# A graph layer with experts: w1 loaded per tile by ScalarE, and stage A's histogram with four one-hot places

### What does this kernel compute?

```
x: 6250 x 256;  src, dst: 206250 edges (sorted by dst, one loop edge per node)
deg_out, deg_in = counts of src and dst, at least 1
m = segment_sum((x * rsqrt(deg_out))[src], dst) * rsqrt(deg_in)
h = m @ W_gc + b_gc + x @ W_res + b_res
logits = h @ Wg + bg;  vals, idx = top_k(logits, 2);  gates = softmax(vals)     # 64 experts
expert e (at most 1024 rows):  gelu(rows @ w1[e] + b1[e]) @ w2[e] + b2[e]        # w1[e]: 256x512, w2[e]: 512x256
y = h + sum over the 2 experts of gate * expert(h)
out = layernorm(x + batchnorm(y) * gamma + beta)
```

### What was edited?

*Expert tiles.* The ring of w1 with eight places and VectorE's copy are gone. ScalarE loads w1 of a tile from DRAM into one of four places (`w1t`), four loads ahead of the loop and then one per tile behind the gelu, for the tile three after the one in layer 1. TensorE's layer 1 waits for that load (`w1_in`). The w_landed wait moves from VectorE's copy to ScalarE's gelu. ScalarE's loop body holds four tiles, not eight, and a tile's word now names the expert of the tile four on. SyncE loads w2 and b2 only, and starts with expert 2 after the second gather of rows, not the fourth; at the end it waits for the last w1 loads.

*Stage A.* The one-hots of the histogram have four places: two where they were, two over `src_i` and `digit_i`, which are read before. VectorE's loops of two groups become loops of four, with single groups at the ends. `count_window` has two Sign passes per tile; the third bound of the check is done by one wide pass per nine tiles (three in all) over the affine result. `hi_w` moves into `edge`, and VectorE computes it and `low_w` before it waits for `window_counted`; the check needs three small instructions more.

```diff
 RING = 8
 AHEAD = 6
+ASTEP = 4
+W1RING = 4
...
-        hist_lo = [part(AW + s * HB1, HB1).bitcast(BF16).rearrange("p (c v t) -> p c v t", v=LO, t=2) for s in range(2)]
-        hist_wide = [part(AW + 2 * HB1 + s * HB2, HB2).bitcast(BF16) for s in range(2)]
+        HB = HB1 + HB2
+        hist_at = [AW, AW + HB, 0, HB]
+        hist_lo = [part(at, HB1).bitcast(BF16).rearrange("p (c v t) -> p c v t", v=LO, t=2) for at in hist_at]
+        hist_wide = [part(at + HB1, HB2).bitcast(BF16) for at in hist_at]
...
-        w1s = part(0, RING * K * H).rearrange("p (s k h) -> p s k h", s=RING, k=K)
+        w1t = part(0, W1RING * K * H).rearrange("p (s k h) -> p s k h", s=W1RING, k=K)
...
             def load_weights(e, s):
-                sp.dma_start(w1s[:, s, :, :], w1[ds(e, 1), :, :].rearrange("e (k p) h -> p (e k) h", p=P)).then_inc(w_in[s], 16)
...
-            sp.wait_ge(xg_in[3], 16)
+            sp.wait_ge(xg_in[1], 16)
...
-                for m in range(3):
-                    count_below(spare[:, m * P:(m + 1) * P], tile, below[:, m, ds(t, 1)], signs[:, 2 + m, ds(t, 1)])
+                for m in range(2):
+                    count_below(spare[:, m * P:(m + 1) * P], tile, below[:, 1 + m, ds(t, 1)], signs[:, 3 + m, ds(t, 1)])
                 nc.scalar.activation(rel_w[:, t, :], tile, ACT.Identity, bias=first_n[:, t:t + 1], scale=float(NB))
+                if t % NTB == NTB - 1 or t == NWT - 1:
+                    c = t // NTB
+                    n = t + 1 - c * NTB
+                    act.drain()
+                    nc.scalar.activation(spare[:, 0:n * P], rel_w[:, c * NTB:t + 1, :].rearrange("p t c -> p (t c)"), ACT.Sign,
+                                         bias=eps_c[:, :], scale=1.0, accum_out=signs[:, 2, c:c + 1])
...
+            def load_w1(s, e):
+                act.dma_start(w1t[:, s % W1RING], w1[ds(e, 1), :, :].rearrange("e (k p) h -> p (e k) h", p=P)).then_inc(w1_in[s % W1RING], 16)
             def gelu(t, s, e):
+                landed = act.to_reg(e + 1)
+                act.wait_ge(tiles_ready, 1)
+                act.wait_ge(w_landed, landed)
...
-            with act.Fori(0, TLOOP // RING) as i:
-                with act.If(i * RING < last + 1):
-                    for s in range(1, RING + 1):
+            with act.Fori(0, TLOOP // ASTEP) as i:
+                with act.If(i * ASTEP < last + 1):
+                    for s in range(1, ASTEP + 1):
...
-                            e = expert_before(t)
+                            code = word(t)
                             turned(t + 1, s + 1)
-                            gelu(t - 1, s - 1, e)
+                            gelu(t - 1, s - 1, act.snap(code & (NEXP - 1)))
+                            load_w1(s + W1RING - 1, act.snap((code >> EB) & (NEXP - 1)))
...
-                pe.wait_ge(w1_ready, t + 1)
+                pe.wait_ge(tiles_ready, 1)
+                pe.wait_ge(w1_in[s % W1RING], i * (16 * RING // W1RING) + (s // W1RING * 16 + 16))
...
+            dve.wait_ge(src_w_in, 16 * NWT)
+            dve.wait_ge(lists_out, 16)
+            dve.tensor_scalar(hi_w, src_w, P.bit_length() - 1, None, ALU.logical_shift_right)
+            dve.drain()
+            dve.scalar_tensor_tensor(low_w, hi_w, float(-P), src_w, ALU.mult, ALU.add)
             dve.wait_ge(window_counted, 1)
-            dve.wait_ge(src_w_in, 16 * NWT)
-            dve.tensor_scalar(hi_w, src_w, P.bit_length() - 1, None, ALU.logical_shift_right)
-            dve.drain()
-            dve.scalar_tensor_tensor(low_w, hi_w, float(-P), src_w, ALU.mult, ALU.add)
             dve.tensor_tensor(rel_w, rel_w, hi_w, ALU.add)
...
-            def stage_w1(t, s, e):
-                ws = dve.snap(e & (RING - 1))
-                landed = dve.to_reg(e + 1)
-                dve.wait_ge(tiles_ready, 1)
-                dve.wait_ge(w_landed, landed)
-                dve.wait_ge(h_done, t + 1)
-                dve.tensor_copy(w1c[s % 2], w1s[:, ds(ws, 1), :, :].rearrange("p s k h -> p (s k) h")).then_inc(w1_ready, 1)
```

More of the change, by code:

```diff
@@ L152, in gnn_kernel @@
         pick = part(A1, 4 * P).rearrange("p (m n) -> p m n", m=4)
-        spare = part(A1 + 4 * P, 3 * P // 2).bitcast(BF16)
+        NTB = -(-NWT // 3)
+        spare = part(A1 + 4 * P, NTB * P // 2).bitcast(BF16)
         A2 = AW - NWT * ROW
@@ L185, in gnn_kernel @@
         T5 = T4 + RING * D
-        w1c = [part(T5 + s * K * H, K * H).rearrange("p (k h) -> p k h", k=K) for s in range(2)]
         b1_s = work[0:NEXP, T5:T5 + H]
@@ L234, in gnn_kernel @@
         held = sb("held", [P, 1])
+        shown = sb("shown", [P, 1])
         general_f = sb("general_f", [1, 1])
@@ L564, in _ @@
                 sp.wait_ge(y_out[s], sent)
+            for s in range(W1RING):
+                loaded = sp.to_reg(((n_tiles + (2 * W1RING - 2 - s)) // W1RING) * 16)
+                sp.wait_ge(tiles_ready, 1)
+                sp.wait_ge(w1_in[s], loaded)
             pairs = ytab[0:2 * N, :].rearrange("(n k) d -> n (k d)", k=2)
@@ L975, in multiply, with feats_step @@
                 last.then_inc(multiplied, 1)
-            def feats_step(b, s, pair=None):
+            def feats_step(b, s, pair=None, at=0):
                 if not isinstance(b, int) or b + 1 < NB:
@@ L1005, in _ @@
             pe.matmul(hist_ps, zeros[:, 0:P], zeros[:, 0:LO], start=True, stop=False, skip_group_check=True)
-            with pe.Fori(0, LEAD) as i:
-                for s in range(2):
-                    count(i * 2 + s, s)
+            for g in range(2 * LEAD):
+                count(g, g % 4)
             pe.wait_ge(weights_in, NW)
@@ L1313, in _ @@
             dve.drain()
+            for s in range(2, 4):
+                dve.memset(hist_wide[s][:, HC * HI:], 0.0)
+            dve.drain()
             dve.wait_ge(rows_counted, 1)
@@ L1324, in count_pairs @@
             def count_pairs(first, end):
-                with dve.Fori(first, end) as i:
-                    for s in range(2):
-                        count(i * 2 + s, s)
+                a, z = first + first % 2, end - end % 2
+                for g in range(2 * first, 2 * a):
+                    count(g, g % 4)
+                if z > a:
+                    with dve.Fori(a // 2, z // 2) as i:
+                        for s in range(4):
+                            count(i * 4 + s, s)
+                for g in range(2 * max(z, a), 2 * end):
+                    count(g, g % 4)
             count_pairs(0, 1)
@@ L1672, in _ @@
                             code = dve.value_load(tile_i[0:1, 0, ds(t, 1)], min_val=0, max_val=((XMAX + 1) << 2 * EB) - 1)
-                            with dve.If(t < last):
-                                stage_w1(t + 1, s + 1, dve.snap((code >> EB) & (NEXP - 1)))
                             result(t - 1, s - 1, dve.snap(code & (RING - 1)))
```

74 lines of the change are left out of this document (39 added, 35 removed).

### What does the profiler show before the change?

One profiled execution on the slowest core, in us unless ns is written; L12 is line 12 of the kernel. 1 busy time (PEld: TensorE's weight loads), 2 busy tenths in 40 slices (PEclk: granted clock), 3 DMA queues, 4 the chain that ended last, 5 costly groups with the idle time before them and its releaser, 6 DMA issues.

```text
span 1653.6 us, 42138 instructions
## 1 busy us (share of the span) xinstructions
PE 1483.0 (90%) x11682; PEld 1253.0 (76%) x11683; DVE 1096.2 (66%) x2604; ACT 697.4 (42%) x1610; POOL 469.6 (28%) x442
## 2 busy tenths in 40 slices
PE   5988858999999999999999997699999999999662
PEld 4866747877777787777777786688888888888562
DVE  6976898787788788788778775344444444444377
ACT  1647765443434344434443442233333333333257
POOL 4356100112112112111111212455555555555100
PEclk9998979999999999999999998799999999999785
DMA  9212110101101101101101022786667856763594
GB/s 295 80 61 60 58 37 10 43 14 39 51 13 38 51 13 38 51 13 38 37 27 38 20 71 71 230 271 224 214 218 247 270 178 226 251 215 97 186 301 151
DMA packets 146095, 188.11 MB, mean 114 GB/s; under 512 B 16117, under 2 KB 114200, under 8 KB 145763
## 3 DMA queue, kind: packets, MB, share of 16 engines
q1 hardware_dynamic: 126034, 150.59, 27.8%
q0 software_dynamic: 18144, 35.99, 6.8%
q10 hardware_dynamic: 1872, 1.02, 0.2%
HBM read 141.42 MB, written 51.21 MB: 116 GB/s over the span
## 4 chain that ended last, share of the span: by engine, by line
PE 76%; DVE 6%; issue 5%; ACT 4%; DMA 2%; another core or an unknown queue 2%; DVEq 2%; SPq 1%; POOL 0%; ACTq 0%; POOLq 0%
PE banks L1070 32%; PE banks L1176 13%; PE banks L1185 12%; PE banks L1058 9%; PE banks L974 4%; DVE work L1282 3%; PE banks L955 2%; PE banks L1162 1%; ACT counts_r L803 1%; PE banks L1089 1%; DMA big<-ytab 1%; SPq L571 1%; DVE stats L1738 1%; PE banks L1079 1%
## 5 line engine op out<-in xcount | busy, mean ns | idle before, releaser
L1070 PE MATMUL banks<-parts_r,counts_r 128*128 128x512 f32 x2401 | 609.0, 401 | 13.6 <-ACT counts_r L803 12.6
L1070 PEld LDWEIGHTS banks<-parts_r,counts_r 128*128 128x128 f32 x2401 | 437.1, 189 | 107.2 <-issue 22.3
L803 ACT CAST counts_r<-banks 128x784 fp32r<-128x784 f32 x392 | 301.8, 816 | 445.1 <-PE banks L1058 426.4
L1282 DVE TENSOR_TENSOR work<-edge,iota_two 128x1024 bf16<-128x1024 bf16 (+1 forms) x784 | 435.9, 622 | 47.5 <-PE banks L1058 36.0
L637 POOL DMA_INDIRECT lists<-entry,slot x98 | 120.1, 1225 | 735.4 <-DVEq L1541 661.3
L1176 PE MATMUL banks<-work 128*128 128x128 f32 x1984 | 250.9, 280 | 11.7 <-ACT work L862 4.1
L1176 PEld LDWEIGHTS banks<-work 128*128 128x128 f32 x1984 | 233.6, 193 | 25.2 <-issue 17.0
L1185 PE MATMUL banks<-big,work 128*128 x992 | 234.7, 380 | 1.5 <-ACT work L873 1.5
L1652 DVE COPY work<-work 128x1024 f32 x125 | 94.7, 757 | 184.9 <-PE banks L1176 101.3
L1058 PEld LDWEIGHTS banks<-work 128*128 128x128 bf16 x3136 | 152.8, 98 | 71.8 <-issue 70.4
L1058 PE MATMUL banks<-work 128*128 128x98 bf16 x3136 | 184.8, 210 | 17.8 <-DVE work L1282 9.0
(11 more groups left out here) (219 smaller groups left out, 1182.6 us busy)
## 6 DMA issues: line engine op xcount, KB each, us to landing
work<-in_L_gnn_w_dram SPq DMA_DIRECT2D x64, 512.0 KB
big<-in_L_gnn_w_dram SPq DMA_DIRECT2D x64, 512.0 KB
ytab<-zeros SPq DMA_DIRECT2D x11, 1024.0 KB
big<-in_L_gnn_b_dram SPq DMA_DIRECT2D x64, 128.0 KB
restab<-big SPq DMA_DIRECT2D x7, 896.0 KB, 4.0
big<-xtab SPq DMA_DIRECT2D x7, 896.0 KB
res_mem<-restab SPq DMA_DIRECT2D x24, 256.0 KB, 2.9
xtab<-pair_mem SPq DMA_DIRECT2D x24, 256.0 KB, 2.2
```

The source lines that it names most:

```text
L803: nc.scalar.copy(counts[h][:, :, i * WB * WN:(i + 1) * WB * WN].rearrange("p b (h w) -> p h b w", h=2), built_ps[i % 2][:, :, 0:WB * WV // ...
L1070: last = pe.matmul(agg_ps[h], counts[h][:, b, :], parts[:, b, :], start=(b == 0), stop=(b == NB - 1))
L1282: return dve.tensor_tensor(hot, digits.rearrange("p (c t) -> p c t", t=2).unsqueeze(2).to_broadcast([P, c, n, 2]), iota_two[:, 0:n, :].uns ...
```

### How fast was the old version?

| | |
|---|---|
| runs | 1649.5 us median of 3 (1649.35 to 1653.19) |
| the profiled execution, its own time | 1655.46 us |
| its span | 1653.6 us |
| TensorE, busy | 1483.0 us (90%) |
| VectorE, busy | 1096.2 us (66%) |
| ScalarE, busy | 697.4 us (42%) |
| GpSimd, busy | 469.6 us (28%) |
| mean granted clock of TensorE | 0.957 |

### Faster or slower?

The kernel now needs 1.4% less time.

| | before | after |
|---|---|---|
| median of the runs, first comparison (4 runs each) | 1649.9 us | 1630.8 us (1627.8 to 1632.0) |
| ratio of the runs, 95% interval | | 0.9863 (0.9836 to 0.989) |
| profiled execution: its time, its span | 1655.5, 1653.6 us | 1630.1, 1628.2 us |
| second comparison, another chip (9 and 5 runs) | 1656.7 us | 1629.7 us, ratio 0.9843 (0.9825 to 0.9862) |

The change makes the kernel 19 us faster in the first comparison and 27 us in the second. The forecast was 1607 us, 43 us less than before; the range (1590 to 1632) holds the result at its very edge, and the gain is about half of the forecast one. (The ratio is not the quotient of the two medians above it; that is 0.9884 and lies in the same interval.) The profiled execution of before lay 5.6 us above its median and that of after did not, so the two profiles differ by 25.4 us, the medians by 19.1.

The account below looks back on a forecast made before the run. TensorE was taken as the bound, held up by VectorE's w1 copy in the tiles and by turn-taking in stage A. 1655.5 - 25 - 18 = 1612.5, less 6 for the median: 1607 us, range 1590 to 1632.

Parts of the forecast that it names:

- Tiles, -25: Expert tiles: without the w1 copy and its wait a tile takes 3.74 us; 25 of 30.2 us taken as gain.
- Transfers, share 0.94: Expert tiles: 1.16 MB a tile at 328 GB/s takes 3.53 us, narrowly under the 3.74 us tile.
- Rival 3: Expert tiles: transfers become the bound, 4.37 us a tile at 265 GB/s, slower at 1678 us; chance 0.06.
- The loop's start, taken as 0: Start of the tile loop: four w1 loads in flight beside list and first gathers, -1 to +3 us, taken as 0.
- Four places, -6: Stage A up to the edge words: VectorE may run four groups ahead, saving 6 of its 8 us idle.
- Sign passes and half the window's excess, -12: Stage A's window: 5.3 us less ScalarE work plus half of 13 us excess, 75.5 to 63.7 us.
- The digits, -1: End of stage A's window: digit instructions of 5.3 us no longer wait for the window; 1 us taken as gain.
- Stage A together: Stage A: 6 + 12 + 1 - 0.8 = 18 us gained from places, sign passes and digits, less added small instructions.
- Rival 2: Stage A gains only 8 us: longer stall at the first window tile, then lower clock; 1617 us, chance 0.14.
- Rival 1: Expert tiles: ScalarE becomes the bound, about 3.95 us a tile, gaining 5 us; 1627 us, chance 0.13.
- The base: Whole kernel: gains subtracted from the profiled 1655.5 us, then 6 us taken off for the median of the runs.
- Signs named ahead: Profile after: tiles at 3.74 us, no copy, DMA share near 0.9, aggregation 18 us earlier, VectorE's wait under 10.

Follow-up runs that it names:

- tiles_only: The full change with stage A's part undone, so only the expert tiles changed against the kernel before: 1632.9 us beside 1653.4, ratio 0.9878.
- tiles_signs: tiles_only plus two sign passes per tile of destinations and the moved digits, with two one-hot places and old loops: 1614.4 us beside 1634.6, ratio 0.9869.
- after_two_places: The full change with the histogram's one-hots back in two places, all else as changed: 1632.5 us beside 1653.4, ratio 0.9878.
- signs_late_gate3: tiles_signs with two of the first four w1 loads issued later and SyncE's burst held until the fourth gather: 1631.1 us beside 1656.7, ratio 0.9849.

### Why was the prediction right, and where it was wrong?

- **Tiles, -25: right.** 25.4 us in tiles_only, 23.2 by the second profile of before. The reading of L1176's 0.35 us behind the copy was the cause, the floor of 3.74 us held, ScalarE's added work hid. In the full change the long tile took 5.3 of it, which no term had.
- **Transfers, share 0.94: right in sign, the full rate mis-sized.** The share was 0.91 at 300 GB/s. But "226/0.69 = 328 GB/s for full engines" took a share for a measure of room: the engines gave 368 GB/s in the same loop. The 375 GB/s of the earlier trace rows had been the better row. The 341 GB/s that the Trainium skill, "DMA: Bandwidth & Descriptors", "Measured", gives for 1 MB loads is under what this case shows as well. Rival 3 was far off, not narrow; as a mechanism it showed only at the loop's start, when the burst of SyncE met late w1 loads (3.71 us).
- **The loop's start, taken as 0, bounds -1 to +3: +1.** The third tile's transpose starts 32.4 us behind the start of the aggregation's last matmul instead of 31.5. The first gather landed 2.5 us later behind 2 MB of w1, and the copy that fell away gave some of that back.
- **Four places, -6: over-sized.** The first gather behind the edge words is issued at 88.0 to 91.0 us in the four profiles with four places and two passes, mean 89.1, and at 90.2 to 95.9 in the six that leave stage A's work as it was, mean 92.0: 2.8 us, not 6, and inside the spread of one kernel.
- **Sign passes and half the window's excess, -12: the step that failed.** The window, measured as for tiles_signs, takes 68.4 to 71.6 us in those four, mean 70.6, and 73.0 to 75.7 in those six, mean 74.3: 3.7 us less, not 12. "Neither engine is full: they take turns" put the blocks' 4.05 us down to the hand-over. (42 blocks start in these 162 us, so the mean is 3.86.) A block with nothing in the way took 3.0 to 3.2 us in before already, TensorE's own work. The mean came from blocks of 4 to 8.5 us. In before six idle stretches of 1.1 to 2.3 us lie among them behind 90 us, most with half clock behind, and they stand where gathers run (busy 16.1 of 22 us with gathers, 22.0 without). The long blocks are there with two sign passes, and with four places too, where the idle time is split into shorter pieces (last section). tiles_signs gained 1.5 us for the 5.3 us of work removed. My low end did name this ("only the 5.3 us of the sign passes stay, or none"), but the range went down to 10 us for stage A only.
- **The digits, -1: under-sized.** The third wide instruction starts 2.7 to 3.2 us behind ScalarE's last affine pass in the four profiles with four places, and 5.4 in before: 2.2 to 2.7 us. With two places it starts 5.8 to 5.9 us behind it, so there they gave nothing.
- **Stage A together.** Those four reach the aggregation at 237.1 to 245.9, mean 240.9, and those six at 245.7 to 253.3, mean 248.6 (timelines): about 8 us for the 18 forecast. How they divide between the places, VectorE's loops of four and the written-out loop isn't shown: after_two_places has the loops without the places and stands at 243.1, tiles_signs and signs_late_gate3 have neither and stand at 247.3 and 249.0.
- **Luck.** Stage A's 8 us lie under the 10 that the range's upper end allowed for it, and the long tile was no term at all. The result is inside the range because that end let the tiles give 8 us only, and they gave 25.
- **Rivals.** Rival 2 had the size (stage A about 8 us) with another cause: it saw the stall at the first window tile, which grew from 0.9 to 2.2 us and not to 8, and not the other pauses beside the gathers. Its 1617 and the 5.3 us of the long tile make 1622, and the two comparisons gave 19 and 27 us less than 1649.5, 1631 and 1623. Rival 1's 1627 is nearest to the result, but its mechanism isn't there.
- **The base.** I subtracted from 1655.5 and moved the sum by 6 us to the median. Two profiles of before differ by 5.6 us at the aggregation alone, so a term read in one profile of stage A carries that much.
- **Signs named ahead:** steady tiles at 3.73, no copy, share near 0.9: seen. The aggregation 18 us earlier: 6.8. VectorE's wait under 10: 10.7, and worthless as a sign, since it came back under another name.

### What carries over to other kernels?

A mean over a stretch is not a rate: list the single steps first, and if the undisturbed step already equals the engine's own work, a deeper buffer or a lighter neighbour buys little; look for what stands beside the disturbed steps. A copy that a matmul starts 0.35 us behind, time after time, is worth exactly the gap to the clean step. And look at code far from the edit: a loop written out early in a program can cost a later loop as much as the edit gains.

### What did the runs show of the hardware?

- In stage A, gathers by a list of addresses hold TensorE up though it has no part in them: 73% busy beside them, 100% beside plain copies of as many bytes. It isn't so everywhere: beside the gathers of the expert tiles TensorE is 99% busy.
- With four places TensorE has pauses inside a group of 16 matmuls that don't depend on anything; the timeline of one such group in after, ahead of a block at half clock. There are 19 to 26 in 28 to 190 us in the kernels with four places, at most 6 in the other ten:

```profile
163.20 0.31 PE L982 MATMUL banks<-work 128*128 128x64 bf16 x5 [0.46 <-issue]
163.98 0.22 PE L982 MATMUL banks<-work 128*128 128x64 bf16 x2 [0.46 <-issue]
164.70 0.31 PE L982 MATMUL banks<-work 128*128 128x64 bf16 x5 [0.50 <-issue]
165.46 0.26 PE L982 MATMUL banks<-work 128*128 128x64 bf16 x3 [0.45 <-issue]
```

- The DMA share goes above 1 (1.04 at 368 GB/s): at 0.91 it isn't nearly full.
- Chips differ by as much as the change brings: before took 1634.6 us on one and 1656.7 on another. The aggregation, the same code in every kernel, takes 755.9 to 759.3 us in the four profiles of the faster chip and 771.1 to 774.5 in the other ten. The clock isn't it: from 260 to 1000 us the granted clock is 1.00 in tiles_only and in tiles_signs (the faster chip), and TensorE is busy 726.7 and 736.9 of the 740 us.
